# A graph network of four layers: edge tables held on the chip, and the source part of layer 1 by pairs of chunks

**Profiler page.** How to read it: one execution, slowest core, us unless ns; L and a number is a source line. 1 busy time by engine, 2 the same in 40 slices (tenths; PEclk the granted TensorE clock), 3 DMA queues, 4 the chain that set the end, 5 groups by cost and what they waited for, 6 DMA issues and landing times. The chain is left out here.

```text
span 4924.9 us, 57046 instructions
## 1 busy us (share of the span) xinstructions
PE 3694.1 (75%) x13232; PEld 2139.1 (43%) x13248; DVE 3015.6 (61%) x10104; ACT 2587.1 (53%) x4786; POOL 1608.5 (33%) x1614
## 2 busy tenths in 40 slices
PE   5677266477755477758799998989998979997762
PEld 1222144356543355644345553434443434445652
DVE  6888366466657588854444447854556864336874
ACT  0233034466658566656444445645554644666873
POOL 0577466355530243427610003400002410002436
PEclk9888677788876689879899999989999999996555
DMA  1443234444435444449665557855667855556863
GB/s 28 126 108 99 44 101 111 100 131 132 130 94 145 112 113 129 125 125 247 201 207 185 181 180 255 269 176 190 203 204 231 272 172 168 153 153 213 274 220 112
DMA packets 711649, 790.47 MB, mean 161 GB/s; under 512 B 180390, under 2 KB 415110, under 8 KB 711220
## 3 DMA queue, kind: packets, MB, share of 16 engines
q1 hardware_dynamic: 654518, 684.04, 46.2%
q0 software_dynamic: 49600, 89.68, 6.5%
q10 hardware_dynamic: 7200, 13.11, 0.7%
HBM read 475.95 MB, written 313.99 MB: 160 GB/s over the span
## 5 line engine op out<-in xcount | busy, mean ns | idle before, releaser
L831 POOL DMA_INDIRECT gs_hs<-scratch_hr,gs_ix x200 | 206.3, 1031 | 1299.7 <-DMA gs_ix<-scratch_index 1254.0
L2477 DVE COPY pbn_z<-pbn_p 128x512 f32<-128x512 f32 (+1 forms) x294 | 202.8, 690 | 619.8 <-PE pbn_p L2446 619.6
L2446 PE MATMUL pbn_p<-pbn_y,l_w 128*128 128x512 f32 x1176 | 550.7, 591 | 0.0
L2397 ACT ACTIVATE pbn_y<-pbn_p,norm 128x512 f32<-128x512 f32 (+1 forms) x588 | 423.9, 770 | 200.2 <-PE pbn_p L2437 198.7
L2090 PE MATMUL gs_p<-gs_h,l_w1e 128*128 128x512 f32 (+1 forms) x784 | 360.8, 604 | 56.0 <-ACT gs_h L2102 30.3
L1681 PE MATMUL f_po<-wts,f_hid 128*128 128x128 f32 (+1 forms) x784 | 203.5, 351 | 257.1 <-DVE f_vv L1781 257.1
L2437 PE MATMUL pbn_p<-pbn_h,l_w1e 128*128 128x512 f32 (+1 forms) x784 | 372.0, 598 | 20.8 <-ACT pbn_h L2382 20.8
L2446 PEld LDWEIGHTS pbn_p<-pbn_y,l_w 128*128 128x128 f32 x1176 | 223.3, 190 | 278.5 <-issue 276.2
L2583 POOL TENSOR_TENSOR rn_x<-rn_x,bias_rows 128x512 f32<-128x512 f32 x98 | 124.3, 1268 | 645.0 <-DMA rn_x<-scratch_x 644.8
L2132 DVE BATCH_NORM_STATS2 node_stats<-gs_p 128x6 f32<-128x512 f32 x392 | 247.5, 682 | 112.7 <-PE gs_p L2090 112.7
L1681 PEld LDWEIGHTS f_po<-wts,f_hid 128*128 128x128 f32 (+1 forms) x784 | 158.1, 250 | 291.0 <-issue 291.0
(11 more groups left out here) (440 smaller groups left out, 9239.9 us busy)
## 6 DMA issues: line engine op xcount, KB each, us to landing
scratch_zb<-pbn_z SPq DMA_DIRECT2D x194, 256.0 KB
scratch_hr<-pbn_r SPq DMA_DIRECT2D x194, 256.0 KB, 2.5
scratch_x<-e_xo SPq DMA_DIRECT2D x100, 256.0 KB, 3.1
f_x<-in_x SPq DMA_DIRECT2D x97, 256.0 KB
scratch_x<-f_x SPq DMA_DIRECT2D x97, 256.0 KB
pbn_x<-scratch_x SPq DMA_DIRECT2D x97, 256.0 KB
gs_zn<-scratch_zb SPq DMA_DIRECT2D x97, 256.0 KB, 5.7
pbn_z<-scratch_zb SPq DMA_DIRECT2D x97, 256.0 KB
```

The source lines that it names most:

```text
L831: pool.indirect_dma_start(out=out[:, g, :], out_offset=None, in_=table, in_offset=bass.IndirectOffsetOnAxis(ap=ix[:, g * NIX + k:g * NIX + ...
L2397: act.activation(y[:, s, k, 0:n], p1[s % 2][k][:, 0:n], ACT.Relu, scale=norm1[:, 0, k:k + 1], bias=norm1[:, 1, k:k + 1]).then_inc(own_a, o ...
L2446: last = pe.matmul(p2[s % 2][:, 0:n], env.w2[:, i, k, :], y[:, s, k, 0:n], start=k == 0, stop=k == 1)
L2477: v.tensor_copy(z2[:, s, 0:n], p2[s % 2][:, 0:n]).then_inc(written, 1)
```

**Timings so far.**

| what | value |
|---|---|
| time, median of 3 runs | 4927.12 us (4922.52 to 4929.13) |
| profiled execution, its own time | 4927.01 us |
| its span | 4924.9 us |
| busy: TensorE, VectorE, ScalarE, GpSimd | 75%, 61%, 53%, 33% |
| first to last index load of edge layer 0 | 585.0 to 863.4 us |
| the same in edge layer 1 | 921.8 to 1374.7 us |
| the same in edge layer 2 | 1684.9 to 2114.3 us |
| index load ahead of the first states | 2189.3 us |
| the same in the two stages of gathered states | 2965.5 to 3973.8 us |
| GpSimd idle before gathers there, until index loads landed | 1254.0 us in all |
| window 1530 to 1580 us (source part): busy VectorE, ScalarE | 41.43 and 45.94 us of 50 |
| one table load of ScalarE there, three functions with one each a chunk | 1283 ns |

**Computes.**

```python
x = _layernorm(x + _L0_gnn_ref(x, edge_index, edge_weight, ...))       # sum of weighted x[src] by dst, two products
x = _layernorm(x + _L1_gnn_ref(x, edge_attr_128, edge_index, ...))
x = _layernorm(x + _L2_gnn_ref(x, L2_gnn_W, L2_gnn_b, edge_index))     # maximum over the edges of a destination
x = _layernorm(x + _L3_gnn_ref(x, edge_index, edge_attr_128, ...))     # three rounds with batch norms

def _L1_gnn_ref(node, edge, edge_index, Wn, We1, be1, We2, be2, W2, b2, W3, b3):
    def ssp(x):
        return jax.nn.softplus(x) - LOG2
    xn = node @ Wn
    f = ssp(edge @ We1 + be1)
    f = f @ We2 + be2
    msg = xn[edge_index[1]] * f
    agg = jax.ops.segment_sum(msg, edge_index[0], num_segments=N)
    h = ssp(agg @ W2 + b2)
    h = h @ W3 + b3
    return node + h
```

**Change tried.** Four tables (index, factor, rank, key) become tensors in SBUF that live from the start to the end of the program. The stages that make them write into them, the stores to HBM and the loads per chunk go away, and so do the semaphores on which the gathers waited for them. Chunk `c` reads `ix[:, c, :]` in place of the loaded buffer `ix[:, s, :]`.

```diff
+        env.ix = ctx.enter_context(nc.sbuf_tensor("all_index", [P, CH, G * NIX], i32))
+        env.fl = ctx.enter_context(nc.sbuf_tensor("all_factor", [P, CH, G * NFL], fp32))
+        env.rk = ctx.enter_context(nc.sbuf_tensor("all_rank", [P, T], i32))
+        env.ki = ctx.enter_context(nc.sbuf_tensor("all_keys", [P, T, 2], i32))
...
-                sp.dma_start(D["index"], ixi[:, :, :].rearrange("p t k -> p (t k)")).then_inc(stored, 16)
-                sp.dma_start(D["factor"], fl[:, :, :].rearrange("p t k -> p (t k)")).then_inc(stored, 16)
-                sp.dma_start(D["rank_s"], rki[:, :]).then_inc(stored, 16)
-                sp.wait_ge(stored, 96)
+                sp.wait_ge(stored, 48)
...
                 def load(c, j, s):
                     if not first(j):
                         sp.wait_ge(summed, c + 1 - NS)
-                        sp.sem_inc(own, 1)
-                        sp.wait_ge(got[s], 128 * j)
                     sp.sem_inc(own, 1)
-                    sp.dma_start(ix[:, s, :], iv[:, c, :]).then_inc(filled[s], 16)
-                    sp.dma_start(fl[:, s, :], fv[:, c, :]).then_inc(filled[s], 16)
                     sp.dma_start(keep[:, s, :], kv[bass.ds(c, 1), :].broadcast_to([P, W])).then_inc(filled[s], 16)
...
                 def gather(c, j, s):
                     if not first(j):
                         pool.wait_ge(added, c + 1 - NS)
-                    pool.wait_ge(filled[s], 48 * (j + 1))
                     pool.sem_inc(own, 1)
-                    gather4(pool, xs[:, s, :, :], A["x"], ix[:, s, :], IX_SRC, got[s])
-                    gather4(pool, xd[:, s, :, :], A["x"], ix[:, s, :], IX_DST, got[s])
+                    gather4(pool, xs[:, s, :, :], A["x"], ix[:, c, :], IX_SRC, got[s])
+                    gather4(pool, xd[:, s, :, :], A["x"], ix[:, c, :], IX_DST, got[s])
```

```diff
-        mr, keep = m.sb("mr", NS, G, MROW), m.sb("keep", NS, W)
-        tm, po, ph = m.ps("tm"), m.ps("po"), [m.ps("ph0"), m.ps("ph1")]
+        mr, keep = m.sb("mr", R8, G, MROW), m.sb("keep", R8, W)
+        tm, po = m.ps("tm"), [m.ps("po0"), m.ps("po1")]
+        ph = [m.ps(f"ph{k}") for k in range(4)]
...
+                    pool.tensor_tensor(xb[:, s, :, :], mr[:, r, :, F:2 * F], mr[:, r, :, F:2 * F], ALU.add)\
+                        .then_inc(based, 1)
...
-                pipeline(st, CH, NS, (2, filt), (0, scan), (3, finish), (2, measure))
+                pipeline(st, CH, NS, (7, finish), (0, scan), (4, filt), (5, add), (5, measure))
...
+                def soft(q):
+                    act.wait_ge(hidden, pair(q)[-1] + 1)
+                    if q >= 2:
+                        act.wait_ge(filtered, 2 * q - 2)
+                    for c in pair(q):
+                        act.activation(sp_r[:, c % NS, :], ph[c % 4][:, :], ACT.Relu, bias=env.col["L1_gnn_b2"])
+                        last = act.activation(sp_t[:, c % NS, :], ph[c % 4][:, :], ACT.Abs, bias=env.col["L1_gnn_b2"])
+                    last.then_inc(own_a, 1)
+                    act.wait_ge(own_a, 3 * q + 1)
+                    for c in pair(q):
+                        last = act.activation(sp_t[:, c % NS, :], sp_t[:, c % NS, :], ACT.Exp, scale=-1.0)
+                    last.then_inc(own_a, 1)
+                    act.wait_ge(own_a, 3 * q + 2)
+                    for c in pair(q):
+                        last = act.activation(sp_t[:, c % NS, :], sp_t[:, c % NS, :], ACT.Ln, bias=1.0)
...
+                def root(q):
+                    act.wait_ge(measured, pair(q)[-1] + 1)
+                    first_slot, n = 2 * q % NS, len(pair(q))
+                    act.activation(sd[:, first_slot:first_slot + n, :], mv[:, first_slot:first_slot + n, :, 1],
+                                   ACT.Sqrt, bias=env.eps[:, 2:3]).then_inc(rooted, 1)
+                for q in range(pairs + 2):
+                    if q >= 2:
+                        root(q - 2)
+                    if q < pairs:
+                        soft(q)
...
-                pipeline(Steps(pe, own), CH, NS, (0, turn), (2, project), (0, hide))
+                pipeline(Steps(pe, own), CH, NS, (0, turn), (4, project), (0, hide))
```

More of the change, by code:

```diff
@@ L24 @@
 NS = 4
+R8 = 8
 HI = -(-N // W)
@@ L823, in views @@
 def views(D):
-    return (D["index"].rearrange("p (c k) -> p c k", c=CH), D["factor"].rearrange("p (c k) -> p c k", c=CH),
-            D["keep_d"].rearrange("(c w) -> c w", w=W))
+    return D["keep_d"].rearrange("(c w) -> c w", w=W)
 def gather4(pool, out, table, ix, k, sem):
@@ L893, in edge_layer0 @@
                                              "added measured rooted normed own_v own_a own scaled")
-        iv, fv, kv = views(D)
+        kv = views(D)
         with nc.Block() as block:
@@ L937, in weigh @@
                         k = g * NFL + FL_W
-                        v.tensor_scalar(ms[:, s, g, :], xs[:, s, g, :], fl[:, s, k:k + 1], None, ALU.mult).then_inc(own_v, one(st))
+                        v.tensor_scalar(ms[:, s, g, :], xs[:, s, g, :], fl[:, c, k:k + 1], None, ALU.mult).then_inc(own_v, one(st))
                     v.wait_ge(own_v, steps(st))
@@ L943, in scan @@
                     v.wait_ge(turned, c + 1)
+                    v.wait_ge(filled[s], 16 * (j + 1))
                     start = 0.0 if first(j) and s == 0 else agg[:, (s - 1) % NS, W - 1:W]
@@ L1051, in edge_layer1 @@
         tde, pe1, pf, px = (m.ps(n) for n in ("tde", "pe1", "pf", "px"))
-        (filled, edges_in, factors_in, ranks_in, got, got_src, stored, sent, turned, turned_e, copied_x, copied_e, hidden, softened, filtered, projected, multiplied,
+        (edges_in, got, got_src, stored, sent, turned, turned_e, copied_x, copied_e, hidden, softened, filtered, projected, multiplied,
          measured, rooted, normed, own_v, own_a, own) = m.sems(
-            "filled* edges_in* factors_in* ranks_in* got* got_src* stored* sent* turned turned_e copied_x copied_e hidden softened filtered projected multiplied "
+            "edges_in* got* got_src* stored* sent* turned turned_e copied_x copied_e hidden softened filtered projected multiplied "
             "measured rooted normed own_v own_a own")
-        iv, fv, kv = views(D)
-        rv = D["rank_s"].rearrange("p (c g) -> p c g", c=CH)
+        kv = views(D)
         with nc.Block() as block:
@@ L1060, in _ @@
             def _(sp):
[L1061 to L1066, removed]
                 def load_edges(c, j, s):
@@ L1072, in load_edges @@
                     sp.dma_start(ea[:, s, :, :], rows4(D["edges"], c)[:, :, 0:F]).then_inc(edges_in[s], 16)
[L1074 to L1084, removed]
                 def store(c, j, s):
@@ L1090, in _ @@
                 nf.begin_loads(sp)
-                blend(Steps(sp, own), nodes, 2, (0, nf.load(sp)), (0, load, True), (0, load_edges, True),
-                      (2, load_factors, True), (2, load_ranks, True), (7, nf.store(sp)), (10, store, True))
+                blend(Steps(sp, own), nodes, 2, (0, nf.load(sp)), (0, load_edges, True), (7, nf.store(sp)), (10, store, True))
                 nf.end_stores(sp)
@@ L1258, in source_layer1 @@
 def source_layer1(nc, env, D):
+    pairs = (CH + 1) // 2
     with ExitStack() as ctx:
         m = Mem(nc, ctx, "s1")
-        mr, keep = m.sb("mr", NS, G, MROW), m.sb("keep", NS, W)
-        agg, sp_t, sp_r, fs = m.sb("agg", NS, W), m.sb("sp_t", 2, W), m.sb("sp_r", 2, W), m.sb("fs", NS, W)
-        vv, stats, mv, sd, xo = m.sb("vv", G, F), m.sb("stats", G, 6), m.sb("mv", G, 2), m.sb("sd", G), m.sb("xo", NS, G, F)
-        tm, po, ph = m.ps("tm"), m.ps("po"), [m.ps("ph0"), m.ps("ph1")]
-        (filled, stored, turned, summed, hidden, softened, filtered, projected, added,
+        mr, keep = m.sb("mr", R8, G, MROW), m.sb("keep", R8, W)
+        agg, sp_t, sp_r, fs = m.sb("agg", NS, W), m.sb("sp_t", NS, W), m.sb("sp_r", NS, W), m.sb("fs", NS, W)
+        xb, vv, stats, mv = m.sb("xb", NS, G, F), m.sb("vv", NS, G, F), m.sb("stats", G, 6), m.sb("mv", NS, G, 2)
+        sd, xo = m.sb("sd", NS, G), m.sb("xo", NS, G, F)
+        tm, po = m.ps("tm"), [m.ps("po0"), m.ps("po1")]
+        ph = [m.ps(f"ph{k}") for k in range(4)]
+        (filled, stored, turned, summed, hidden, softened, filtered, projected, based, added,
          measured, rooted, normed, own_v, own_a, own) = m.sems(
-            "filled* stored* turned summed hidden softened filtered projected added measured rooted normed own_v own_a own")
+            "filled*8 stored* turned summed hidden softened filtered projected based added measured rooted normed "
+            "own_v own_a own")
         kv = D["keep_s"].rearrange("(c w) -> c w", w=W)
@@ L1273, in load @@
                 def load(c, j, s):
-                    if not first(j):
-                        sp.wait_ge(added, c + 1 - NS)
+                    r = c % R8
+                    if c >= R8:
+                        sp.wait_ge(summed, c + 1 - R8)
+                        sp.wait_ge(based, c + 1 - R8)
                     sp.sem_inc(own, 1)
```

(135 more changed lines are left out.)

86 lines of the change are left out of this document (34 added, 52 removed).

**Estimate beforehand.** It took GpSimd's gathers to pace edge layer 0, TensorE the last layers' gather stages, and VectorE to be as tight as ScalarE in the source part. Sum: 4927 - 25 - 8 + 5 = about 4899 us, 8 times in 10 between 4868 and 4921.

**Effect.** New time over old: 0.9852, so faster.

The changed kernel takes 4851.77 us (median of 4 runs, 4848.73 to 4854.75) where the kernel before took 4924.82 us beside it (4919.78 to 4929.13): 73 us less, ratio 0.9852, 95% interval 0.9835 to 0.9869. The profiled execution took 4851.87 us, with a span of 4850.1 us.

A forecast was written before the change was run, and what follows sets the result against it.

The forecast's parts named there:

- starts of stages: First index load of each stage and the three table stores: their removal should give some 8 us.
- source part: Source part of layer 1: ScalarE's pitch drops, VectorE stays just as tight and the pipeline deepens; taken as +5 us.
- gathered states: Two gather stages of the last layers: GpSimd waits 1254 us for the index, but TensorE is nine tenths busy; nothing counted.
- Layer 0, 25 us: Edge layer 0: GpSimd's gathers set the pace; 25 of about 33 us of surplus standstill counted as gained.
- surplus pauses: Edge layer 0: GpSimd stood still 62.8 us ahead of 99 gathers where 30 would do, about 33 us surplus.
- waiting for the root: Source part: VectorE gains one wait on the paired root, 0.6 us a pair.
- filling: Source part: the pipeline grows from three to seven chunks deep, costing some 8 us.
- The prediction's way to a slower kernel: Source part becomes one loop, GpSimd's addition slowing VectorE, 1.5 us a chunk longer; layer 0 gains half: 4940 us; slower 0.06.

**Why the prediction was wrong.**

The prediction was 4899 us, between 4868 and 4921; the measured time was 4851.77 us. The direction was right, the size was not: 28 us forecast, 73 measured. The step that failed most is the one on the starts of stages, 8 us forecast where the three stretches that hold them lost 29.8 us; the source part came out 13 us better than forecast, and the gathered states, put at nothing, gave about 10 us.

**The main cause of the gain** is that gathers no longer wait for loads that stood in the sync engine's one queue behind other things. Layer 0 is its largest part: from its first gather on it takes 295.3 us in place of 324.0. With layer 0's old loads and wait put back alone into the changed kernel (and the stores of the tables that they need), the time rose to 4892.86 us and the stage to 322.7 us. With the loads put back but nothing waiting for them, in layers 0, 1 and 2, the kernel took 4856.93 us: it is not the traffic. And with the tables still loaded chunk by chunk, but these loads ahead of the stores in the queue, layer 0 took 295.3 us too. The Trainium skill, page "DMA: Bandwidth & Descriptors", section "Anatomy of one DMA — SWDGE (gpsimd) path", says that a wait on a semaphore is served by the issuing sequencer before it dispatches a transfer, not by the DMA engines; the traces agree, a store that waits for its norm held up the loads behind it, and the swap alone freed them.

**Layer 0, 25 us: right.** The prediction held that the gathers set the pace of this stage and that their surplus pauses would go. The stage gained 28.7 us, GpSimd's pauses ahead of the gathers of source rows fell from 62.8 to 29.9 us, and gathers now run at 1.25 us each.

**Starts of stages, 8 us: the step that failed.** The prediction took "some 8 us" for the first index loads of all stages and the three table stores together, and gave no reason for the size. The time up to the first gather of layer 0 alone fell by 8.0 us (590.3 to 582.3). With the three stores back but no gather waiting for a load that gather came at 583.6 us, with layer 0's gathers waiting too at 588.3: the first load was the larger part. Layers 1 and 2 added 10.2 and 11.6 us. There the first index load was issued behind one that took 6.95 and 7.00 us to issue; the first gather of layer 1 came 11.4 us after the stage began and comes after 0.6 us now (877.6 to 878.2). The first product of layer 1 comes 10.2 us earlier, and from there to the end the stage takes 491.2 us before and after, so its whole gain is the start; in layer 2 the first difference of rows comes 9.2 us earlier. With the first index load ahead of the table of free nodes, in the kernel before, layers 1 and 2 took 544.2 and 504.2 us, where with the same swaps but that table still first they took 551.9 and 510.2. For layer 2 this last difference is within the scatter of the stage, which took 495.5 to 502.7 us in three kernels with the same code for it. A look at the first microseconds of each stage would have shown the 7 us; the page's sums hide a wait that happens once.

**Gathered states, 0 us: too little.** GpSimd's 1254 us of waiting for the index in the two gather stages of layer 3 were counted as costing nothing, and nearly all of it did: GpSimd is still idle 1272.3 us ahead of these gathers, 1299.7 before. Yet from the aggregation of the statistics (`c_mv`) ahead of each of the two stages to the next one behind it, they took 270.6 and 268.5 us before and 264.5 and 264.7 us after. The difference is beyond the scatter: these two stages took 267.7 to 271.7 us in the three kernels that load the index for each chunk, and 263.5 to 266.9 us in the four that keep it on the chip. The first gather came 11.0 and 10.4 us after these statistics and now comes after 7.6 us in both. That the earlier start is the cause is only argued; no run isolated it.

**Source part, +5 us: the wrong sign.** The prediction expected VectorE, with "almost no idle time", to keep its pitch, because it would lose 0.3 us a chunk of waits on itself and gain as much waiting for the root, and it added 8 us of filling. ScalarE did fall off the path, and VectorE did stay near it, but both sizes were off. VectorE was idle 8.6 of 50 us before (41.43 busy, 1530 to 1580 us), about 1.2 us a chunk, so more could go: the mean pitch over the last 18 of 24 steps from scan to scan fell from 7.12 to 6.58 us, 9.8 us in all. The paired root did cost VectorE a wait of 0.42 us for each pair. The filling was counted as a loss only. The first store came 36.9 us after the first load instead of 26.8, and the time from last scan to last store grew from 20.3 to 34.9 us; but in the steps of filling VectorE does scans alone, and the first six steps took 23.7 us instead of 36.7. So the deeper pipeline cost 1.6 us net, and the stage is 7.9 us shorter. With the old source part in the changed kernel it took 194.2 us and the kernel 4858.81 us, so this part is a tenth of the gain; which of its parts (pairs, buffers, lags, GpSimd's addition) shortened the pitch was not run apart. The prediction's way to a slower kernel was one loop through the filter, the projection, the hidden product, the transposes and the scan, 1.5 us a chunk longer. That loop did form, but at 6.6 us; GpSimd's addition did not slow VectorE's scans, 1.28 us before and after. The Trainium skill, page "ScalarE: Activation LUTs", section "What ACT_TABLE_LOAD costs", gives 1283 ns for a table load; the trace agrees, 1283 ns each. Here most of the saved loads bought nothing: ScalarE's busy time in this stage fell by 52 us and the stage by 7.9.

**What to carry to other kernels.**

A transfer that something waits for must not stand in a queue behind one that waits itself: before tables are moved or loads removed, see whether a change of order in the queue gives the same, as it did in layer 0. Read the first 20 us of each stage by themselves; a wait that occurs once a stage does not show among the large groups of a page, and here the first products of two stages came 10.2 and 9.2 us earlier without it. And a deeper pipeline is no pure cost: the work that the filling steps do not do makes them short, so the stage's whole length must be summed, not the filling alone. Last, read a stage's gain against what the same stage takes in kernels that did not change it: here that scatter was up to 7 us.

**What the runs showed of the hardware.**

The issue of a transfer can take 7 us, and it is the one behind that is slow: after the load of the table of free nodes (128 partitions, 98 x 4 elements from a rearranged view) the next transfer on the sync engine's queue took 6.87 to 8.72 us to issue, in layers 1 and 2 of all seven kernels, be it 256 KB of node rows or a small index load, while the load of the table itself showed 0.36 to 0.51 us. When layer 1's index load went ahead of the table, it took 0.34 us. The table is read in runs of four elements, 128 x 98 = 12,544 of them. The Trainium skill, page "DMA: Bandwidth & Descriptors", section "Why a DMA increments its semaphore by 16 and not by 1", says that one descriptor moves one contiguous run of the last dimension. That these many descriptors are what holds the next issue is an explanation that fits, and was not tested with another layout of the table.

GpSimd's addition of 128 x 512 elements took 1.48 us (median) in the source part and 1.27 us in the last node stage; why the two differ was not tested. In the source part it was off the loop: GpSimd waited 114 us of that stage for VectorE to free a buffer.
